# A transformer block on eight cores: normalisation by blocks, and a new order for q/k chunks, outputs and projections

**Profiler page.** How to read it: one execution, slowest core, us unless ns; L and a number is a source line. 1 busy time by engine, 2 the same in 40 slices (tenths; PEclk the granted TensorE clock), 3 DMA queues, 4 the chain that set the end, 5 groups by cost and what they waited for, 6 DMA issues and landing times.

```text
span 95.5 us, 2393 instructions; the slowest of 8 cores (92.8 to 95.5 us)
## 1 busy us (share of the span) xinstructions
PE 84.5 (88%) x934; PEld 73.6 (77%) x935; DVE 60.1 (63%) x158; ACT 54.5 (57%) x116; POOL 44.1 (46%) x63
## 2 busy tenths in 40 slices
PE   3987699499999999999965799999999999999960
PEld 1327498385999998888853578998898999999950
DVE  5856895979805606987959773389859434651531
ACT  1697371484886676996784356775560219990000
POOL 6920649181399200098495000499889990000000
PEclk9999999999999999999999555999999999999999
DMA  1999999999994179999890000000000000200132
GB/s 12 235 217 281 281 232 196 224 264 281 233 322 153 23 151 140 215 214 213 55 230 23 0 0 0 7 0 0 0 0 0 0 0 7 62 0 0 31 93 65
DMA packets 5679, 10.65 MB, mean 111 GB/s; under 512 B 662, under 2 KB 3870, under 8 KB 5572
## 3 DMA queue, kind: packets, MB, share of 16 engines
q1 hardware_dynamic: 5648, 10.49, 47.8%
q10 hardware_dynamic: 20, 0.02, 0.2%
HBM read 9.76 MB, written 0.74 MB: 110 GB/s over the span
## 4 chain that ended last, share of the span: by engine, by line
PE 62%; DVE 13%; DMA 10%; ACT 5%; POOL 4%; SPq 2%; issue 2%; ACTq 0%
PE ring L853 15%; PE ring L1015 10%; DMA raw<-in_w_qk 10%; PE ring L860 8%; PE ring L991 5%; PE score L947 5%; PE ring L918 3%; PE pv L971 3%; PE pt L957 3%; PE ring L993 3%; DVE newton L540 2%; PE ring L847 2%; PE ring L929 2%; POOL wqk L289 2%; DVE u_tmp L649 2%
## 5 line engine op out<-in xcount | busy, mean ns | idle before, releaser
L853 PE MATMUL ring<-tok,wfc 128*128 128x256 f32 (+1 forms) x126 | 17.3, 295 | 0.1
L853 PEld LDWEIGHTS ring<-tok,wfc 128*128 128x128 f32 (+1 forms) x126 | 16.3, 197 | 0.8 <-ACT g L431 0.4
L860 PE MATMUL ring<-tok,wqk 128*128 128x256 f32 (+1 forms) x98 | 13.9, 286 | 1.6 <-DVE tok L592 0.9
L289 POOL TENSOR_TENSOR wfc<-fc_raw,wfc 128x288 fp32r<-128x288 f32 (+1 forms) x12 | 9.5, 821 | 12.6 <-ACT wfc L367 8.9
L1015 PE MATMUL ring<-wfc,g_hi 128*128 128x288 f32 x72 | 14.6, 298 | 0.0
L860 PEld LDWEIGHTS ring<-tok,wqk 128*128 128x128 f32 (+1 forms) x98 | 12.5, 189 | 2.2 <-issue 1.2
L311 POOL TENSOR_TENSOR g_lo<-g,g_hi 128x256 fp32r<-128x256 f32 x9 | 7.0, 785 | 9.9 <-ACT g_hi L435 9.9
L1015 PEld LDWEIGHTS ring<-wfc,g_hi 128*128 128x128 f32 x72 | 11.5, 188 | 0.0
L431 ACT ACTIVATE g<-ring 128x256 f32<-128x256 f32 x18 | 6.9, 383 | 7.1 <-PE ring L853 5.3
L1015 PE MATMUL ring<-wfc,g_lo 128*128 128x288 f32 x36 | 10.7, 296 | 0.0
L606 DVE TENSOR_REDUCE row_max<-score 128x8 f32<-128x512 f32 x8 | 5.5, 687 | 4.7 <-PE score L947 4.6
(11 more groups left out here) (124 smaller groups left out, 165.7 us busy)
## 6 DMA issues: line engine op xcount, KB each, us to landing
ada_space<-ada_scratch SPq DMA_DIRECT2D x8, 288.0 KB, 8.1
ada_space<-in_w_late SPq DMA_DIRECT2D x1, 1296.0 KB, 16.9
raw<-in_w_fc SPq DMA_DIRECT2D x3, 432.0 KB, 12.7
fc_raw<-in_w_fc SPq DMA_DIRECT2D x2, 576.0 KB, 18.6
ada_space<-in_w_early SPq DMA_DIRECT2D x1, 648.0 KB, 6.4
x_sb<-in_x SPq DMA_DIRECT2D x2, 288.0 KB, 6.4
raw<-in_w_qk SPq DMA_DIRECT2D x2, 288.0 KB, 8.7
fc_raw<-in_w_fc SPq DMA_DIRECT2D x1, 441.0 KB
```

Of the source, the lines that this page charges most:

```text
L289: last = pool.tensor_tensor(to[:, part], of[:, part], upper[:, part], ALU.subtract)
L853: return mm(to[0:count, 0:HT], w[rows, of_w, channels], tok[rows, of_tok, half(g_)], start=k == 0, stop=k == len(PASSES) - 1)
L860: return mm(to[:, kind * HT:(kind + 1) * HT], wqk[rows, of_w, at:at + P], tok[rows, of_tok, half(g_)], start=start, stop=stop)
```

**Starting point.**

| what | value |
|---|---|
| median of 3 runs (97.33 to 98.05) | 97.8 us |
| the profiled execution's own time | 97.33 us |
| its span on the slowest core, core 6 | 95.5 us |
| spans of the eight cores | 92.8 to 95.5 us |
| TensorE matmul busy | 84.5 us (88%) |
| VectorE, ScalarE, GpSimd busy | 60.1, 54.5, 44.1 us |
| TensorE busy, 46.00 to 50.80 us | 3.33 of 4.80 us, granted clock 1.00 |
| TensorE busy, 50.80 to 55.50 us | 3.55 of 4.70 us, granted clock 0.73 |
| TensorE busy, 55.50 to 60.50 us | 5.00 of 5.00 us, granted clock 0.57 |

**Task.**

```
ada = silu(c) @ W_ada + b_ada
shift_msa, scale_msa, gate_msa, shift_mlp, scale_mlp, gate_mlp = split(ada, 6)
h = layernorm(x) * (1 + scale_msa) + shift_msa           # x: 64 x 64 x 288
x = x + gate_msa * attention(h)                          # 16 heads of 18
h = layernorm(x) * (1 + scale_mlp) + shift_mlp
x = x + gate_mlp * (gelu(h @ W_fc1 + b_fc1) @ W_fc2 + b_fc2)   # 288 -> 1152 -> 288
```

**Change tried.** The first half's normalisation is done in pieces: columns 0 to 127 of both tiles, then the rest of both; TensorE's transposes of the three blocks wait and signal block by block. All four first q/k chunks are closed and copied before TensorE transposes the second half and before ScalarE splits the value weights. Tile 2's `outputs` come before the root of tile 0 on VectorE, and tile 3's `outputs` between `ln2(0)` and `ln2(1)`. On GpSimd the roots of tiles 0 and 1 come earlier among the subtractions for fc2. Tiles 2 and 3 are projected into the two score banks instead of ring banks, and tile 3's output transposes and projection come before the up product instead of between its chunks.

```diff
 RING_ORDER = (...
-              + [("ot", 0), ("pr", 0), ("ot", 1), ("v", 2), ("pr", 1), ("v", 3), ("ot", 2), ("ln", 0), ("ln", 1), ("pr", 2)]
-              + [("fc1", 0, c) for c in range(2)] + [("ot", 3)] + [("fc1", 0, c) for c in range(2, 6)] + [("pr", 3)]
-              + [("fc1", 0, c) for c in range(6, 8)] + [("ln", 2), ("fc1", 0, 8), ("fc2", 0), ("fc2", 1), ("ln", 3)]
+              + [("ot", 0), ("pr", 0), ("ot", 1), ("v", 2), ("pr", 1), ("v", 3), ("ot", 2), ("ot", 3), ("ln", 0), ("ln", 1)]
+              + [("fc1", 0, c) for c in range(8)] + [("ln", 2), ("fc1", 0, 8), ("fc2", 0), ("fc2", 1), ("ln", 3)]
+OF_SCORES = [("pr", 2), ("pr", 3)]
...
# GpSimd
-            for n in range(4):
-                fc2_lo(n)
+            fc2_lo(0)
+            fc2_lo(1)
             roots(0, 1, 3)
+            fc2_lo(2)
             roots(1, 1, 4)
+            fc2_lo(3)
...
# ScalarE
-            take_qk(0, 0)
+            for c in range(HEADS4 // 2):
+                take_qk(0, c)
             hi(s_v_ld, 16, wv[:, A_HI, :], v_raw[:, 0, :])
             hi(s_v_ld, 16, wv[:, B_HI, :], v_raw[:, 1, :])
             hi_rest(s_v_ld, 16, wv[0:RB, R, :], v_raw[0:RB, 2, :])
-            for c in range(1, HEADS4 // 2):
-                take_qk(0, c)
...
             take_v(3)
+            take_pt(3, 1)
             take_ot(2)
-            take_pt(3, 1)
+            fc2_hi(2)
+            take_ot(3)
             t2_hi(0)
             t2_hi(1)
-            fc2_hi(2)
             nc.scalar.activation(table[0:1, 1:2], ident[0:1, 0:1], ACT.Gelu_apprx_tanh)
             gelu(0, 0)
-            gelu(0, 1)
-            take_ot(3)
-            gelu(0, 2)
-            gelu(0, 3)
-            for c in range(4, 8):
+            for c in range(1, 8):
                 gelu(0, c)
...
# VectorE
-            normalise(0)
-            normalise(1)
+            normalise(0, slice(0, P))
+            normalise(1, slice(0, P))
+            normalise(0, slice(P, 2 * P), "rest")
+            normalise(1, slice(P, 2 * P), "rest")
...
             k = variance(1, 1, k)
+            outputs(2)
             k = root(0, 1, 3, k)
-            outputs(2)
+            ln2(0)
+            outputs(3)
             k = root(1, 1, 4, k)
-            ln2(0)
             ln2(1)
             t2_lo(0)
-            outputs(3)
             t2_lo(1)
...
# TensorE
             def transpose_first_norm(g_, blocks=(0, 1, 2)):
                 for n in blocks:
                     for t in range(TH):
-                        if n == 0:
-                            pe.wait_ge(s_xhat, g_ * TH + t + 1)
+                        if n < 2 - g_:
+                            pe.wait_ge(s_xhat, (n + g_ * 2) * TH + t + 1)
...
-                    if n > 0:
+                    if n > 0 or g_ == 0:
                         last.then_inc(s_ht1, 1)
...
             def project(t):
+                if ("pr", t) in OF_SCORES:
+                    pe.wait_ge(s_sub, NT * 2)
...
-            transpose_first_norm(1)
             end_first_q_and_k(2)
             end_first_q_and_k(3)
+            transpose_first_norm(1)
...
             weigh_values(3, 0)
+            weigh_values(3, 1)
+            project(2)
+            transpose_outputs(3)
             transpose_second_norm(0)
-            weigh_values(3, 1)
             transpose_second_norm(1)
-            project(2)
+            project(3)
             pe.wait_ge(s_w_lo, FC1_LO)
-            up(0, 0, 2)
-            transpose_outputs(3)
-            up(0, 2, 6)
-            project(3)
-            up(0, 6, 8)
+            up(0, 0, 8)
             transpose_second_norm(2)
             up(0, 8, FC)
```

More of the change, by code:

```diff
@@ L164, in bank @@
                 return pv_ps
+            if use in OF_SCORES:
+                return score[OF_SCORES.index(use)]
             return ring[RING_ORDER.index(use) % RING]
@@ L544, in root, with normalise @@
                 return k + 3
-            def normalise(t):
+            def normalise(t, *parts):
                 m, r = moments[:, t, 0:1], rstd[:, t:t + 1]
[L548 to L551, removed]
+                for part in parts:
+                    if part == "rest":
+                        to = h[:, t, 2 * P:2 * P + RW].rearrange("p (r c) -> p r c", r=USED)
+                        of = x_sb[:, t, 2 * P:C].unsqueeze(1).to_broadcast([P, USED, REM])
+                    else:
+                        to, of = h[:, t, part], x_sb[:, t, part]
+                    last = v.tensor_scalar(to, of, m, r, ALU.subtract, ALU.mult)
+                last.then_inc(s_xhat, 1)
             def modulate(n, op):
@@ L559, in modulate @@
                 if op is ALU.mult:
-                    dve.wait_ge(s_ht1, 1 if n < 2 else 2)
+                    dve.wait_ge(s_ht1, n + 1)
                     v.tensor_tensor(held, held, by[0].unsqueeze(2).to_broadcast([rows, SH, L]), op).then_inc(s_scaled, 1)
@@ L571, in modulate_both @@
                 if op is ALU.mult:
-                    dve.wait_ge(s_ht1, 3)
+                    dve.wait_ge(s_ht1, 4)
                     v.tensor_tensor(held, held, by, op).then_inc(s_scaled, 1)
@@ L581, in modulate_second_rest @@
                 if op is ALU.mult:
-                    dve.wait_ge(s_ht1, 4)
+                    dve.wait_ge(s_ht1, 5)
                     v.tensor_tensor(held, held, by, op).then_inc(s_scaled, 1)
@@ L740, in _ @@
             t1_lo(2)
-            normalise(2)
+            normalise(2, slice(0, 2 * P), "rest")
             dve.wait_ge(s_zero, 2)
@@ L744, in _ @@
             v.memset(v2[L:P, :, :, VW + D:2 * VW], 1.0).then_inc(s_ones, 1)
-            normalise(3)
+            normalise(3, slice(0, 2 * P), "rest")
             modulate_both(ALU.mult)
@@ L805, in claim @@
             def claim(*use):
-                if use == ("qk", 0, 3):
-                    return pv_ps
+                if use == ("qk", 0, 3) or use in OF_SCORES:
+                    return bank(*use)
                 at = RING_ORDER.index(use) - RING
```

**Predicted.** The prediction took TensorE to set the pace, with holes, and the chain near 49 us to go through VectorE. It summed 0.6 + 0.5 + 0.5 + 1.7 = 3.3 us, from 97.8 to 94.5 us, range 92.8 to 96.8 us.

**After the run.** The kernel now needs 1.8% less time.

Beside the kernel before on the same chip the ratio is 0.982 (95% interval 0.977 to 0.987), 1.8% faster: 97.52 us become 95.8 us. The ratio leaves out the runs that lie over 1.5% above their kernel's fastest, which are 2 of 12 before and 10 of 12 after, so that it rests on two executions of the changed kernel (95.48 and 95.91 us). Over all 12 runs of each the medians are 97.52 us before (97.00 to 101.22) and 98.02 us after (95.48 to 100.44). So the changed kernel can be faster, and rarely is. Its profiled execution took 98.73 us with a span of 97.0 us.

What follows compares the result with a forecast made beforehand.

Steps and rivals of the forecast that it cites:

- Closing the two q/k chunks ahead of the transposes saves 0.6 us, which TensorE keeps: First half's end: closing the third and fourth q/k chunks early fills TensorE's hole before scores(0); 0.6 us, kept until 45 us.
- The wait of 1.4 us for tile 2's outputs nearly closes, and the first GELU comes 0.5 us earlier: Near 49 us: outputs(2) ahead of the root nearly closes TensorE's 1.38 us idle; the up product's start moves some 0.5 us.
- The wait of about 0.5 us for tile 3's second norm goes, since its projection comes earlier: At 71.52 us: the wait of about 0.5 us for tile 3's second norm goes, its projection coming much earlier.
- Most cores escape the half clock, even odds, 1.7 us: Holes at 49 to 53 us shrink, most cores escape the halved clock: up to 2.7 us, even odds, 1.7 reckoned on average.
- the terms for one core: Gains on a core at full clock: 0.6, 0.5 and 0.5 us, written as together 1.5 us.
- The way to the other side: Up product waits for GpSimd, clock halves over down products: 3 us lost, 1.6 gained, 99.2 us; slower by over 1%: 0.05.

**Why the prediction was right in direction, and half in size.**

**The main cause.** In the kernel before, TensorE had two holes, stretches in which it waits with nothing to do, of 1.4 and 1.1 us between 49 and 53 us, and on six of the eight cores of the profile its granted clock was 0.50, the lower of its two levels, for some 3.4 to 7 us right behind them. With nothing changed but eleven idle products in these holes (products of ones that nobody reads), the kernel took 95.31 us, 0.982 of the time before (0.973 to 0.991): the same as the 0.982 (0.977 to 0.987) of the whole change. The new order itself is worth about 0.5 us: among cores at a mean clock of 0.99 or more the median span is 92.5 us before and 92.0 us after. The Trainium skill describes this under "TensorE: Matmul & The Clock Gate", section "What's actually happening": the array's clock is gated by how busy it has lately been, and activity releases the gate. The runs with filled holes agree: none of their 64 core spans had a mean clock under 0.99.

**Why it is not seen in every run.** The change closed the first of these holes, left 0.69 us of the second, and brought two others. TensorE reaches the late conditioning sooner and waits 0.4 to 1.9 us for its weights on seven of eight cores, where it waited at most 0.5 us before; two of them ran at half clock behind it. And it waits 1.24 us near 63 us; four cores halved the clock behind that. The second hole comes from taking tile 3's output transposes and projection out of the up product: with the normalisation and q/k chunks as before and these two put back among the chunks of the up product it was gone, and the kernel took 95.37 us. At a mean clock from 0.96 to 0.97 the changed kernel's cores also end later, at 95.7 us in the median against 94.8 us before; why is open. Over all runs 25 of 96 core spans have a mean clock below 0.97 (48 of 128 in the kernel before), and since the slowest of eight cores is what is timed, the median of all runs is 98.02 us against 97.52 us. With idle products in both new holes all 32 core spans stood at 0.99 or more and the kernel took 94.54 us, ratio 0.975 (0.967 to 0.983). That these dips of the clock come from the holes is shown by filling them; why a core falls behind a hole in one execution and not in another is open. With the new order from 44 us on alone, the hole near 63 us was the same, and in its profile no core fell.

**"Closing the two q/k chunks ahead of the transposes saves 0.6 us, which TensorE keeps": not borne out.** The scores did start 1.65 us earlier on one core, but the late conditioning behind them only 0.14 us, since it waits for a transfer. How much is kept hangs on when that transfer lands: over the eight cores the late conditioning started 0.3 us earlier in the median, and 1.1 us earlier in the profile of a kernel with this part of the change alone. That kernel showed no gain in time: its fastest run took 96.75 us against 96.69 us, and its core spans at a mean clock of 0.99 or more had a median of 92.4 us against 92.5 us, those from 0.97 to 0.99 one of 93.1 us against 93.6 us. With the rest of the change beside it nothing of it is seen: at 0.99 or more the median is 92.0 us with and without this part. So at most 0.5 us was kept on a core, by these spans, and a wait was added behind which the clock can fall. I had read TensorE as busy without a gap from there on and not asked what the next instruction waits for; the trace of before already had waits of 0.26 to 0.48 us for that transfer on six cores.

**"The wait of 1.4 us for tile 2's outputs nearly closes, and the first GELU comes 0.5 us earlier": right.** On core 1, at nearly full clock in both profiles, they are transposed at 49.04 us instead of 50.90 us, with no idle time ahead. The first GELU moves by less, as forecast: GpSimd's subtractions for the lower parts of the GELU results (`g_lo`), which pace what follows, start at 58.01 us instead of 58.65 us on that core, and 0.14 us of that was there at the late conditioning already.

**"The wait of about 0.5 us for tile 3's second norm goes, since its projection comes earlier": wrong.** The row of before has 0.39 us, and 0.37 us stayed. The projection is earlier by 7 us, but VectorE's list is not: it takes the projection up only behind tile 2's second norm, and that waits for a root from GpSimd. Timeline of core 2 of the changed kernel, VectorE and GpSimd:

```profile
57.73 0.68 DVE L539 TENSOR_TENSOR newton<-rstd 128x1 f32<-128x1 f32 x1 [1.20 <-POOL rstd L273]
...
59.91 1.03 DVE L654 SCALAR_TENSOR_TENSOR u_tmp<-x,moments,ada_space 128x288 f32<-128x288 f32 x1
...
61.73 0.84 DVE L660 SCALAR_TENSOR_TENSOR h<-u_tmp,rstd,ada_space 128x96 f32<-128x96 f32 x1
62.42 1.64 POOL L314 TENSOR_TENSOR g_lo<-g,g_hi 128x256 fp32r<-128x256 f32 x2
62.50 0.45 DVE L646 TENSOR_TENSOR u_tmp<-score,ada_space 128x288 f32<-128x288 f32 x1
```

The first row shows the wait of 1.20 us for tile 2's root, the last is tile 3's attention being added, directly behind tile 2's norm, on a projection that had been ready for some 8 us.

**"Most cores escape the half clock, even odds, 1.7 us": mis-sized.** At 0.99 or more were 28 of 128 core spans before (22%) and 37 of 96 after (39%), not most. The 2.5 us from 97.05 to 94.54 us came only with the new holes filled. The term was also not worked out: even odds on 2.7 us are 1.35 us and not 1.7, and the terms for one core add up to 1.6 us and not to the 1.5 that I wrote beside them. The way to the other side that I named, the clock halving later behind the up product, did happen on four cores while two others fell at 23 us, behind a wait that the prediction did not have; I had given a slower kernel 0.05. In sum 3.3 us were forecast, 1.8% or 1.7 us were measured by the ratio, and over all runs nothing. Right were the mechanism near 49 us and that the clock is the larger part of what can be gained there. That the number was met is partly luck: the 95.8 us of the ratio rest on two of twelve runs. They lie in the range of 92.8 to 96.8 us; the median of all runs, 98.02 us, lies above it.

**What to carry to other kernels.**

A hole of TensorE costs its own length and, at times, a stretch at half clock behind it. Before an order is changed, follow the moved work to the next instruction that waits for something that does not move: a transfer, or another engine's fixed list. Idle products in a hole are the cheap test of how much of a wait is the clock, and here they were worth as much as the new order. When the slowest of eight cores is timed, count the cores by granted clock over many runs, since one profile shows one draw.

**What the runs showed of the hardware.**

Two holes of 1.4 and 1.1 us, the same on all eight cores, were followed by a granted clock of 0.50 on six of them. The mean clocks of a span come in steps: of 128 core spans of the kernel before 28 are at 0.99 or more, 51 at 0.982, 36 at 0.964 and 7 at 0.947 or 0.948. The spans follow them: the median was 92.5 us at mean clocks of 0.99 and more, 93.6 us from 0.97 to 0.99, and 95.0 us below 0.97.

VectorE's step for the second norm (L654 in the changed kernel) took 0.52 us at 52.55 us on core 0, with GpSimd idle, and 1.03 us at 61.17 us, with GpSimd busy throughout; the part over 96 columns (L660) 0.31 and 0.84 us. These longer steps stand right ahead of the hole near 63 us; that they are a good part of it is an estimate from these rows. The Trainium skill, "GPSIMD: programming the Q7 cores", section "Limitations", notes a port to SBUF that GpSimd and VectorE share; these rows agree with it, but no run here took GpSimd's work away to show it.
